# Residual mixture-of-experts kernel: the first weights' load, the second step's product order, and the first element's output layout

**Profile.** How to read it: one execution, slowest core, us unless ns; L and a number is a source line. 1 busy time by engine, 2 the same in 40 slices (tenths; PEclk the granted TensorE clock), 3 DMA queues, 4 the chain that set the end, 5 groups by cost and what they waited for, 6 DMA issues and landing times.

```text
span 514.7 us, 6908 instructions
## 1 busy us (share of the span) xinstructions
PE 506.3 (98%) x2265; PEld 417.6 (81%) x2265; DVE 348.5 (68%) x546; ACT 254.1 (49%) x435; POOL 210.4 (41%) x235
## 2 busy tenths in 40 slices
PE   7999999999999999999999999999999999999997
PEld 6777888888888888888888888888888888787887
DVE  1989676565666666665576565767766668897656
ACT  3746433532343544454433343455465558985464
POOL 2778123331005535643552003375775763652000
PEclk8999999999999999999999999999999999999999
DMA  8746201142232443333111012417341350000013
GB/s 254 154 141 189 83 21 42 41 116 68 68 98 73 101 133 75 105 85 99 50 60 44 0 81 92 135 42 246 103 143 43 102 184 1 1 1 0 1 41 124
DMA packets 62664, 44.26 MB, mean 86 GB/s; under 512 B 33700, under 2 KB 54180, under 8 KB 62628
## 3 DMA queue, kind: packets, MB, share of 16 engines
q1 hardware_dynamic: 62484, 43.68, 28.6%
q10 hardware_dynamic: 144, 0.13, 0.1%
HBM read 30.95 MB, written 12.85 MB: 85 GB/s over the span
## 4 chain that ended last, share of the span: by engine, by line
PE 86%; DVE 3%; ACT 2%; issue 1%; POOL 0%; DVEq 0%; ACTq 0%
PE out_ps L661 15%; PE out_ps L662 15%; PE out_ps L663 15%; PE up_ps L661 13%; PE up_ps L662 13%; PE up_ps L663 13%; DVE hid_lo L1230 1%; DVE up_ps L1219 1%; ACT up_ps L953 1%; PE aux_ps L811 0%; ACT hid_hi L962 0%; PE out_ps L811 0%; DVE stage_up L1259 0%; DVE u L1219 0%; DVE mix L1244 0%
## 5 line engine op out<-in xcount | busy, mean ns | idle before, releaser
L960 ACT ACTIVATE hid_hi<-up_ps 128x512 fp32r<-128x512 f32 x159 | 95.6, 601 | 131.8 <-DVE up_ps L1219 100.2
L551 POOL TENSOR_TENSOR wu_lo<-stage_up,wu_hi 128x896 fp32r<-128x896 f32 x32 | 68.4, 2138 | 198.6 <-ACT wu_hi L970 198.6
L661 PE MATMUL out_ps<-hid_hi,wd_hi 128*128 128x512 f32 x376 | 147.0, 391 | 0.1
L663 PE MATMUL out_ps<-hid_hi,wd_lo 128*128 128x512 f32 x376 | 146.4, 389 | 0.0
L662 PE MATMUL out_ps<-hid_lo,wd_hi 128*128 128x512 f32 x376 | 146.3, 389 | 0.0
L1219 DVE TENSOR_TENSOR up_ps<-up_ps,u 128x512 f32<-128x512 f32 x141 | 98.4, 698 | 55.2 <-PE up_ps L663 51.6
L661 PE MATMUL up_ps<-x_hi,wu_hi 128*128 128x512 f32 x329 | 129.0, 392 | 2.4 <-POOL x_lo L587 1.1
L663 PE MATMUL up_ps<-x_hi,wu_lo 128*128 128x512 f32 x329 | 128.1, 389 | 0.0
L662 PE MATMUL up_ps<-x_lo,wu_hi 128*128 128x512 f32 x329 | 128.0, 389 | 0.0
L1227 DVE SCALAR_TENSOR_TENSOR hid_lo<-up_ps,hid_hi 128x512 fp32r<-128x512 f32 x159 | 108.5, 683 | 23.9 <-ACT hid_hi L960 23.9
L661 PEld LDWEIGHTS out_ps<-hid_hi,wd_hi 128*128 128x128 f32 x376 | 70.6, 188 | 15.0 <-POOL wd_lo L557 0.5
(11 more groups left out here) (150 smaller groups left out, 365.7 us busy)
## 6 DMA issues: line engine op xcount, KB each, us to landing
held_share<-spill SPq DMA_DIRECT2D x12, 512.0 KB, 2.8
stage_up<-in_L_cond_expert_wi_dram SPq DMA_DIRECT2D x32, 128.0 KB, 2.7
stage_dn<-in_L_cond_expert_wo_dram SPq DMA_DIRECT2D x16, 256.0 KB, 3.1
stage_dn<-in_L_cond_share_wo_dram SPq DMA_DIRECT2D x12, 256.0 KB, 4.5
back<-held_share SPq DMA_DIRECT2D x12, 256.0 KB, 3.8
stage_up<-in_L_cond_share_wi_dram SPq DMA_DIRECT2D x22, 128.0 KB, 4.2
spill<-held_share SPq DMA_DIRECT2D x6, 256.0 KB, 3.5
out_dram<-stage_up SPq DMA_DIRECT2D x6, 256.0 KB, 2.3
```

Source lines behind the costliest of these rows:

```text
L551: pool.tensor_tensor(wu_lo[:, j, :, :], stage_up[:, j, 1:8, :], wu_hi[:, j, :, :].bitcast(f32), ALU.subtract).then_inc(wu_ready, 1)
L661: pe.matmul(ps, hi_w, hi_m, start=start, stop=False, skip_group_check=True)
L663: return pe.matmul(ps, lo_w, hi_m, start=False, stop=stop, skip_group_check=True)
L960: act.activation(dst, src, ACT.Relu).then_inc(hi_done, 1)
```

**Old kernel.**

| what | us |
|---|---|
| median of 3 runs (lowest, highest) | 515.68 (514.26, 516.0) |
| the profiled execution | 516.47 |
| its span | 514.7 |
| TensorE busy | 506.3 (98%) |
| VectorE busy | 348.5 (68%) |
| ScalarE busy | 254.1 (49%) |
| GpSimd busy | 210.4 (41%) |

**Reference program.**

```python
# block 0: relu experts (2 of 4, chosen by type) and 3 shared ones, mixed by a gate
s0, s1, s2 = (relu(x @ share_wi[i]) @ share_wo[i] for i in range(3))
out_a = relu(x @ expert_wi[t]) @ expert_wo[t]
out_b = relu(x @ expert_wi[t + 1]) @ expert_wo[t + 1]
expert_out = out_a * wa + out_b * wb
g = softmax(relu(concat(expert_out[:, 0], s0[:, 0], s1[:, 0], s2[:, 0]) @ gate_w1) @ gate_w2)
x = x + expert_out * g0 + s0 * g1 + s1 * g2 + s2 * g3
# block 1: gelu, a shared projection of 192 columns and one of 16 experts for 64
h = gelu(x @ fc1_w.T + fc1_b)
x = x + concat(h @ fc2_w.T + fc2_b, h @ experts_w[index].T + experts_b[index])
```

**Patch.**

- The first weights' load is issued by ScalarE after the identity matrix is made, and SyncE waits for the first piece of x before it issues the third.
- In the first overlapped step, P7, P5 and P4 stand one half product earlier on TensorE; VectorE makes the low part of T1 before the low part of "12", and the low part of "11" after the sum U3.
- The first element's output no longer passes TensorE and ScalarE: VectorE transposes 32 x 32 blocks in steps 44 and 45, and 16 DMAs put the blocks in place. The four turns of the second element stand together, ahead of the last two products.

```diff
@@ sync
                 if t == 0:
-                    w0 = stage_up[:, 0, 0:4, :].rearrange("p s c -> p (s c)")
-                    sp.dma_start(w0.rearrange("p (k n) -> p k n", k=DK),
-                                 share_wi[0][:, 0:2 * P].rearrange("(k p) n -> p k n", p=P)).then_inc(up_loaded[0], 32)
+                    sp.wait_ge(x_loaded[0], 16)
...
-            def store(n):
+            def store_blocks(n):
                 t, k = divmod(n, DK)
-                cols = slice(k * P, (k + 1) * P)
-                sp.wait_ge(y_rows, n + 1)
-                sp.dma_start(out_rows[:, 4 * t:4 * t + 4, cols], nat_y[:, t, :, cols]).then_inc(out_stored, 16)
+                dst = out[0, t * T:(t + 1) * T, :].rearrange("(j i) (k q c) -> i j k q c", i=Q, k=DK, q=NQ)
+                sp.wait_ge(y_back, n + 1)
+                for q in range(NQ):
+                    src = half(t, k)[q * Q:(q + 1) * Q, :].rearrange("i (j c) -> i j c", c=Q)
+                    sp.dma_start(dst[:, :, k, q, :], src).then_inc(out_stored, 16)
...
                 if it in (46, 47):
                     for n in range(2):
-                        store(2 * (it - 46) + n)
+                        store_blocks(2 * (it - 46) + n)
@@ tensor, first_operands
                 up(1, "P2")
+                up(1, "P7")
                 down(0, "22", 1)
-                up(1, "P7")
+                up(1, "P5")
                 down(0, "12", 0)
-                up(1, "P5")
+                up(1, "P4")
                 down(0, "12", 1)
-                up(1, "P4")
                 up(1, "P3")
@@ tensor
-            def turn_y(b, n):
+            def turn_y(n):
                 t, k = divmod(n, DK)
-                pe.wait_ge(out_taken[t], evacuated(t, L1_PASS + b))
-                ps = out_ps[t][k] if b else aux_ps
...
+                pe.wait_ge(out_taken[t], evacuated(t, NP - 1))
                 for j in range(T // P):
                     cols = slice(j * P, (j + 1) * P)
-                    mm = pe.transpose(ps[:, cols], mix[:, TB * b + t, k, cols], ident[:, :])
+                    mm = pe.transpose(out_ps[t][k][:, cols], mix[:, TB + t, k, cols], ident[:, :])
                 mm.then_inc(y_turned, 1)
@@ tensor, down_rows
                     if blk == "11" and i == 0:
-                        pe.wait_ge(y_rows, 4)
+                        pe.wait_ge(mix_step, 4 * B)
...
                     if blk == "22" and i >= 2:
-                        pe.wait_ge(y_rows, 3 + i)
+                        pe.wait_ge(y_rows, i - 1)
@@ tensor, last_step
                 down_rows("11")
-                turn_y(1, 0)
-                turn_y(1, 1)
                 down_rows("21")
-                turn_y(1, 2)
-                turn_y(1, 3)
+                for n in range(2 * DK):
+                    turn_y(n)
                 down_rows("22")
                 down_rows("12")
@@ tensor, main loop
-                if it == 45:
-                    turn_y(0, 0)
-                if it == 46:
-                    turn_y(0, 2)
...
-                if it == 45:
-                    turn_y(0, 1)
-                if it == 46:
-                    turn_y(0, 3)
@@ scalar
+            act.wait_ge(ident_made, 3)
+            w0 = stage_up[:, 0, 0:4, :].rearrange("p s c -> p (s c)")
+            act.dma_start(w0.rearrange("p (k n) -> p k n", k=DK),
+                          share_wi[0][:, 0:2 * P].rearrange("(k p) n -> p k n", p=P)).then_inc(up_loaded[0], 32)
             first_high(0)
...
-                if it in (45, 46):
-                    y_copy(0, 2 * (it - 45))
...
-                if it in (45, 46):
-                    y_copy(0, 2 * (it - 45) + 1)
             for n in range(4):
-                y_copy(1, n)
+                y_copy(n)
@@ vector
+            def y_back_turn(n):
+                t, k = divmod(n, DK)
+                if n == 0:
+                    dve.wait_ge(wu_ready, set_count(L1_SET, J - 1))
+                    dve.wait_ge(mix_step, 4 * B)
+                if k == 0:
+                    dve.wait_ge(out_taken[t], evacuated(t, L1_PASS))
+                dve.transpose(half(t, k), mix[:, t, k, :]).then_inc(y_back, 1)
...
+                if it == 0:
+                    x_lows(0, X_T1)
                 low(it, "12")
...
                 if it == 0:
-                    x_lows(0, X_T1, X_T4)
+                    x_lows(0, X_T4)
...
-                if s < L1_STEP:
+                if 0 < it < L1_STEP - 1:
                     low(s, "11")
...
                     total(s, "U3")
-                    if s >= L1_STEP:
+                    if it == 0 or s >= L1_STEP:
                         low(s, "11")
                     total(s, "22")
...
+                if it in (44, 45):
+                    y_back_turn(2 * (it - 44))
+                    y_back_turn(2 * (it - 44) + 1)
```

More of the change, by code:

```diff
@@ L270, in residual_moe_program @@
         y_turned = sem("y_turned")
+        y_back = sem("y_back")
         y_rows = sem("y_rows")
@@ L528, in _ @@
                     for n in range(2):
-                        store(2 * (it - 46) + n)
+                        store_blocks(2 * (it - 46) + n)
             for i in range(len(LAST_ROWS) - 1):
                 store_rows(i)
-            sp.wait_ge(out_stored, 16 * (4 + len(LAST_ROWS)))
+            sp.wait_ge(out_stored, 16 * (4 * NQ + len(LAST_ROWS)))
         @block.gpsimd
@@ L1039, in take_out, with y_copy @@
                 op.then_inc(out_taken[t], 1)
-            def y_copy(b, n):
+            def y_copy(n):
                 t, k = divmod(n, DK)
-                if b == 0 and n == 0:
+                if n == 0:
                     act.wait_ge(wu_ready, set_count(L1_SET, J - 1))
[L1045 to L1051, removed]
+                act.wait_ge(y_turned, n + 1)
+                act.copy(nat_y[:, TB + t, :, k * P:(k + 1) * P],
+                         out_ps[t][k][:, :].rearrange("p (j c) -> p j c", c=P)).then_inc(y_rows, 1)
             def exp_of_logits(b):
@@ L1257, in add_rows @@
                 if c == 0:
-                    dve.wait_ge(y_rows, 4 + DK * (t + 1))
+                    dve.wait_ge(y_rows, DK * (t + 1))
                 dve.tensor_tensor(at, ps[:, col:col + n * D].rearrange("p (j d) -> p j d", d=D), at, ALU.add)\
```

**After the run.** The edit saved 0.93% of the run time.

The changed kernel takes 510.79 us (510.69 to 510.86, 4 executions) against 515.84 us (514.26 to 516.37, 4 executions) of the kernel before. The ratio is 0.9907, 95% interval 0.9885 to 0.9929: 0.9% faster, 5.0 us by the medians.

What follows compares the result with a forecast made beforehand. TensorE, busy 98% of the span, was taken to bound the kernel. Head 1.5, second step 0.5 and end 1.8 us sum to 3.8 us off 515.68, so 511.9 us, range 510.2 to 513.8.

Steps and rivals of the forecast that it cites:

- The start: Head: weights landed near 5.5 us, TensorE starts at about 6.0 instead of 7.55 us, a gain of 1.5 us.
- The second step: Second step: TensorE's 0.79 us wait for a hidden low part shrinks as P4 comes earlier, counted as 0.5 us.
- The end: Near the end: sixteen transposes leave TensorE, 0.44 us for four, 1.8 us for sixteen; VectorE's four replacements fit.
- The later loads of x: Head: x's second half and later loads issued 1.1 us later, GpSimd already waited for 1.1 us; gain may be partly lost.
- The block stores in runs of 128 bytes: End: sixteen block stores still occupy the wires at the last rows, delaying 5 us to 517 us; slower given 0.02.
- The regrouped last step: Final projection: its order changes but its matmuls remain gapless, worth about 0.

**Why the prediction was right, and where it was too small.**

I forecast 511.9 us, 3.8 us less than before, as a sum of three terms: an earlier start at the head, a shorter wait in the second step, and sixteen transposes taken from TensorE near the end. Measured were 510.79 us, 5.0 us less, which is within the stated range and 0.6 us from its lower end. The way and the three mechanisms were right; two of the terms were too small.

**The main cause.** TensorE bounds the kernel, and the change takes 5.7 us out of its sequence in the two traces: 3.06 us at the head, 0.50 us in the second step, 2.17 us near the end. Of the head's 3.06 us, 1.47 us are the earlier start, and 1.59 us are a low clock that no longer comes. The medians differ by less than the traces, 5.0 us, as the execution profiled before (516.47 us) is one that paid for the low clock in full, and not every one does.

**The start: right.** The weights were to land near 5.5 us and the first product to start at about 6.0 instead of 7.55 us. They landed at 5.50 and it started at 6.08 us. With only the wait put in, which holds back the third and fourth piece of x and the loads behind them, and the weights left on SyncE's queue, they landed at 5.61 us and the kernel took 513.43 us against 516.08; so it is the later issue of those transfers, and not the second queue. The Trainium skill, "DMA: Bandwidth & Descriptors", section "Queues, rings and completion order", says that the queues of SyncE and ScalarE are rings on the same 16 DMA engines and that transfers don't complete in the order of issue. The traces agree with the first: alone on ScalarE's queue the weights landed at 5.50, 5.59 and 6.52 us in three kernels, and at 5.61 us on SyncE's.

**The step that failed: the head was taken for a plain shift.** I counted "a gain of 1.5 us" for the head and looked only at the idle time. The 2.02 us of idle time were paid twice: once as a wait, and once more as a clock of 0.50 from about 8.2 to 11.6 us. The window from 8 to 12 us has a mean clock of 0.57 in the kernel before, which should have gone into the sum. Two runs show that it is the idle time that does it:

| kernel | idle ahead of the first product, us | first product at, us | from it to the first down product, us | lowest clock of a one-us window |
|---|---|---|---|---|
| before | 2.02 | 7.55 | 8.51 | 0.50 |
| before, the idle time filled with products of zeros | 0.41 | 7.82 | 6.94 | 1.00 |
| changed | none listed | 6.08 | 6.92 | 1.00 |
| changed, first weights held back for a later piece of x | 2.10 | 8.14 | 8.41 | 0.50 |

Filling the gap, with no load moved, won 1.57 us behind the first product (8.51 to 6.94), although that product came 0.27 us later because the weights landed later. Making a gap in the changed kernel cost 2.06 us of start and 1.49 us more behind it. It holds beyond the two traces: a fall was recorded in all ten executions with the gap made (mean clock 0.992 to 0.997) and in none of the ten with the gap filled (0.999 or 1.0). The Trainium skill, "TensorE: Matmul & The Clock Gate", section "Part 1: The HAM clock gate", says that the array's clock is cut to half when TensorE has been idle and given back after steady work, and that one kernel's slow start differs from run to run. These traces agree: the clock fell to 0.50 behind 2.02 us of idle time, and the zeros ahead of the gap still took 0.42 us each in some and 0.28 in others.

The times agree in the main. Of 44 executions of the kernel before that were timed beside the experiments, 25 had a mean granted clock of 0.993 to 0.997 and took 515.96 to 517.54 us (median 516.4), and 19 had 0.999 or 1.0 and took 513.45 to 517.17 us (median 514.6). The changed kernel's 4 executions all had 0.999 or 1.0 and spread over 0.17 us. An unrecorded fall doesn't prove full speed: with the load order alone, the profiled execution of 515.64 us ran its first products at half speed under a recorded 1.00, and the upper of the 19 times can be of that kind. The change makes a slow head rare: of the 28 executions of kernels in which SyncE waits and no gap was made, none had a recorded fall, and by their times only that one of 515.64 us was slow.

**The second step: right.** I counted 0.5 us; the wait went from 0.79 to 0.26 us, and 0.50 us more lead stand behind it. With the new load order and the new product order alone the wait was 0.25 us.

**The end: right, and too small by a fifth.** I took 0.44 us for four transposes from one pair of matmul starts, 1.8 us for sixteen. They were worth 2.17 us, 0.54 us for four: a step with two turns was 11.30 us long, and 10.20 us without them. The turn I had picked was a cheap one. At another, the same two starts lie 1.04 us apart (501.95 to 502.99) where 0.46 are due, 0.58 us. With the end of the change alone the kernel took 514.11 us against 516.23.

**What was feared didn't come.** The later loads of x might have lengthened the wait for GpSimd's low part: it stayed at 1.1 us. It stands at 464.66 us before and at 461.06 us after, and the work it waits for came earlier by as much as TensorE: VectorE's sum at 459.86 and 456.25 us, GpSimd's low part at 463.24 and 459.64 us. The block stores in runs of 128 bytes might have held up the last rows: the last of the sixteen was issued at 493.1 us, they landed in 1.7 to 2.7 us, and the first store of the last rows was issued at 503.8 us. VectorE's four turns, 1.29 and 1.30 us for each two, still left it idle for 0.87 and 0.86 us before its next sum. The regrouped last step was counted at 0 and gave 0 (5.77 us ahead at its first product, 5.75 at its last).

**What stays open.** How much of the typical gain the load order gives alone isn't settled to better than a us: 2.5 us by the medians with the weights on ScalarE's queue, 2.65 us with them on SyncE's, and 1.6 us by the ratio 0.9969 of the former, because the kernel before itself takes two kinds of times. It also stays open why the weights landed at 6.52 us in one profiled execution and at 5.50 us in another with the same first loads, and why 19 of 44 executions of the kernel before record no fall.

**What to carry to other kernels.**

An idle stretch of TensorE can cost twice: its own length, and the work that follows at half clock. Here, near the start of the kernel, 1.5 to 1.6 us came on top of 2.0 to 2.1 us in the traces, though not in every execution, and dummy products in the gap bought that part back without moving a load. What makes the first operand late may be what is issued behind it. Hold back the transfers that nobody needs yet, and look at what else is on the wires before giving a transfer its own queue. And find where a gain comes in by following the same instruction through both traces: flat stretches, here 455 us long, rule out most stories at once.

**What the runs showed that was not expected.**

- The recorded granted clock can be 1.00 while TensorE runs slow. At the very start the matmuls of zeros take 0.42 us each, and 0.28 us at 5.14 us in the kernel before, with 1.00 in every window up to 8 us. In the execution of the load order alone that took 515.64 us, two first products took 1.19 instead of 0.70 us under a recorded 1.00. At the head the durations of one kind of matmul are the better witness.
- The length of an idle stretch alone doesn't tell whether the clock falls: 1.04 us did not bring it down with the weights on SyncE's queue, 2.02, 2.10 and 2.27 us did, and 19 of 44 executions of the kernel before show no recorded fall at all. Behind 1.01 us, with the load order alone, TensorE was slow until about 11 us; there its products of zeros had still taken 0.42 us each when it went idle, with the weights on SyncE's queue the last two had taken 0.28. That this made the difference wasn't tested.
- Transposes by TensorE, 128 x 128 in float32, cost 0.54 us for four between other products, and VectorE's block transpose of 128 x 512 cost 0.65 us, off the path.
